# Chunk 0 by plain products, decay tables at the end of the cross stage, context sums split into 512-column pieces

**Profile.** The page is one execution under the profiler, slowest core; times in us unless marked ns, Lnnn a source line. Parts: engine busy times, 40 slices in busy tenths (PEclk is TensorE's granted clock), DMA queues, the critical chain, the costliest instruction groups (busy, mean ns, idle before and its releaser), DMA issues.

```text
span 1710.6 us, 47409 instructions
## 1 busy us (share of the span) xinstructions
PE 1566.7 (92%) x17740; PEld 1273.3 (74%) x17740; DVE 1420.7 (83%) x1868; ACT 1272.2 (74%) x3075; POOL 792.5 (46%) x696
## 2 busy tenths in 40 slices
PE   3999999999999999999999999999999597999998
PEld 2777778777787787777877778778778365777776
DVE  8589888998888898988899888988988646776765
ACT  3588888888888888888888888888888534655554
POOL 5365665655656556566565565655654100000000
PEclk9999999999999999999999999999999675999999
DMA  4156445444454454544544445445455670455551
GB/s 166 45 106 137 121 102 133 107 126 123 104 140 102 120 131 102 135 122 101 134 106 125 124 103 141 101 119 132 104 134 112 149 234 1 151 219 187 212 191 50
DMA packets 442403, 216.03 MB, mean 126 GB/s; under 512 B 416736, under 2 KB 422880, under 8 KB 435568
## 3 DMA queue, kind: packets, MB, share of 16 engines
q1 hardware_dynamic: 442064, 215.07, 46.8%
q10 hardware_dynamic: 288, 0.27, 0.1%
HBM read 111.96 MB, written 0.56 MB: 66 GB/s over the span
## 4 chain that ended last, share of the span: by engine, by line
PE 32%; ACT 21%; DVE 19%; issue 15%; POOL 11%; DMA 1%; ACTq 0%; DVEq 0%; SPq 0%; POOLq 0%
ACT prob L519 14%; PE ps_proj L1099 10%; PE ps_proj L1234 9%; POOL ctx_s L376 8%; DVE cmax L777 8%; PE ps_o L1257 4%; DVE nmax L784 4%; PE ps_s L1116 4%; ACT p_s L530 3%; POOL ctx_s L372 3%; DVE k_s L802 2%; DVE ps_proj L825 2%; ACT ctx_s L442 2%; PE ps_s L1190 1%; PE ps_proj L1170 1%
## 5 line engine op out<-in xcount | busy, mean ns | idle before, releaser
L1099 PE MATMUL ps_proj<-ctx_s,wk_s 128*128 128x256 f16 x4116 | 496.8, 274 | 91.1 <-POOL ctx_s L376 65.2
L1099 PEld LDWEIGHTS ps_proj<-ctx_s,wk_s 128*128 128x128 f16 x4116 | 382.3, 98 | 175.9 <-issue 99.9
L1099 PE MATMUL ps_proj<-wv_s,ctx_s 128*128 128x256 f16 x4116 | 489.8, 273 | 0.0
L519 ACT ACTIVATE prob<-ps_s,nmax 128x256 f32<-128x256 f32 x784 | 360.3, 473 | 101.6 <-DVE nmax L784 101.0
L1099 PEld LDWEIGHTS ps_proj<-wv_s,ctx_s 128*128 128x128 f16 x4116 | 388.2, 98 | 62.8 <-issue 19.4
L790 DVE SCALAR_TENSOR_TENSOR p_s<-prob,p_s 128x1024 f16<-128x1024 f32 x196 | 243.7, 1243 | 80.7 <-ACT p_s L530 80.7
L777 DVE TENSOR_REDUCE cmax<-ps_s 128x4 f32<-128x1024 f32 x196 | 238.6, 1217 | 36.6 <-PE ps_s L1116 36.6
L372 POOL TENSOR_TENSOR ctx_s<-ctx_f,ctx_s 128x512 f16<-128x512 f32 x48 | 57.3, 1193 | 380.1 <-ACT ctx_s L442 380.1
L530 ACT ACTIVATE p_s<-prob 128x1024 f16<-128x1024 f32 x196 | 207.5, 1059 | 6.6
L376 POOL TENSOR_TENSOR ctx_s<-t_f,ctx_s 128x1024 f16<-128x1024 f32 x96 | 202.0, 2123 | 0.0
L1234 PE MATMUL ps_proj<-x_s,wsp 128*128 128x256 f16 x1536 | 179.9, 274 | 4.2 <-issue 3.2
(11 more groups left out here) (156 smaller groups left out, 2016.4 us busy)
## 6 DMA issues: line engine op xcount, KB each, us to landing
ctx_f<-ctxt_dram SPq DMA_DIRECT2D x49, 1024.0 KB, 5.1
wst<-w_dram SPq DMA_DIRECT2D x96, 512.0 KB, 4.9
pt_s<-p_s SPq DMA_TRANSPOSE x392, 2.7
w_in_sb<-w_in_dram SPq DMA_DIRECT2D x1, 3072.0 KB, 10.9
tisa<-tisa_scores SPq DMA_DIRECT2D x3, 1024.0 KB, 14.5
w_f<-wk_dram SPq DMA_DIRECT2D x1, 1024.0 KB, 7.7
w_f<-wv_dram SPq DMA_DIRECT2D x1, 1024.0 KB, 11.5
w_f<-wq_dram SPq DMA_DIRECT2D x1, 1024.0 KB, 13.3
```

The lines of the kernel that those rows point to most:

```text
L519: ins = act.activation(prob[:, g % 2, (2 * b + r) * HC:(2 * b + r + 1) * HC], ps_s[:, b, r * HC:(r + 1) * HC], ACT.Exp, bias=nmax[odd][:, ...
L1099: ins = pe.matmul(ps_proj[:, bank(h, role), sub * QUARTER:(sub + 1) * QUARTER], lhsT, rhs, start=(fresh and sub == 0 and t == 0 and i == 0 ...
```

**Timings so far.**

| what | before |
| --- | --- |
| time, median of 3 runs (lowest, highest) | 1715.77 us (1711.92, 1716.0) |
| the profiled execution: its time, its span | 1712.28 us, 1710.6 us |
| TensorE matmul busy in the span | 1566.7 us (92%) |
| VectorE, ScalarE, GpSimd busy in the span | 1420.7, 1272.2, 792.5 us |
| from 880 to 1300 us of the span: TensorE, VectorE, ScalarE, GpSimd busy | 395.82, 375.54, 350.67, 256.20 us of 420 |
| from 16 to 50 us: TensorE, VectorE, ScalarE, GpSimd busy | 16.89, 29.39, 13.00, 19.47 us of 34 |

**Computes.**

```python
x = x + xattn(layernorm(x), ctx, ctx, Wq, bq, Wk, bk, Wv, bv)   # ctx: 25088 x 512
x = x + attn(layernorm(x), w_in, offsets, amplitudes, sharpness)
x = x + ffn(layernorm(x), Wg, W1, W2, W3)                        # 8 experts, top 2

def xattn(Q, K, V, ...):
    q, k, v = Q @ Wq.T + bq, K @ Wk.T + bk, V @ Wv.T + bv       # 8 heads of 64
    return softmax(q @ k.T / 8) @ v
def attn(...):
    bias[h, i, j] = sum_k amp[h, k] * exp(-abs(sharp[h, k]) * (off[h, k] - (i - j)) ** 2)
    return softmax(q @ k.T * scale + bias) @ v                   # 16 heads of 32
```

**Patch.** Chunk 0's K and V are formed by plain products of the four block pairs (8 products instead of 7, no sums, seeds or additions), from loads of wk and of chunk 0 that come in halves ahead of x. GpSimd forms the weight sums during chunk 0, and the eight matmuls of the identity with itself at the start are gone. The decay arguments, their exponentials and the table's product move to the last steps of the cross stage, and the table's store and diagonal loads stand behind the loop on the queue. In the loop, GpSimd forms the low parts of the context in seven operations of 512 columns instead of one of 512 and three of 1024, three in the first half of a step and four in the second, and each unit waits for its own block; ScalarE copies the first two context sums in the first half. The difference of the running maxima (`step_max`) moves from VectorE to GpSimd.

```diff
@@ queue of the sync engine @@
+            sp.dma_start(w_f[1][:, 0:2, :], wk[:, 0:2, :]).then_inc(wk_loaded[0], 16)
+            sp.dma_start(ctx_f[0][:, 0:2, :], ctxt[0][:, 0:2, :]).then_inc(first_loaded, 16)
+            sp.dma_start(w_f[1][:, 2:4, :], wk[:, 2:4, :]).then_inc(wk_loaded[1], 16)
+            sp.dma_start(ctx_f[0][:, 2:4, :], ctxt[0][:, 2:4, :]).then_inc(ctx_loaded[0], 16)
             sp.dma_start(stream[:, :, :], x.rearrange("a (t r) d -> t (a r) d", r=2)).then_inc(x_loaded, 16)
-            sp.dma_start(w_f[1][:, :, :], wk).then_inc(wk_loaded, 16)
-            load_chunk(0, 0)
...
-            sp.wait_ge(tisa_out, 1)
-            sp.dma_start(tisa_dram..., reli[0:H2, :].bitcast(F32)).then_inc(tisa_stored, 16)
...
             cross_steps(sp, step)
+            sp.wait_ge(tisa_out, 1)
+            sp.dma_start(tisa_dram..., reli[0:H2, :].bitcast(F32)).then_inc(tisa_stored, 16)
+            sp.wait_ge(tisa_stored, 16)
+            for i, (odd, m) in enumerate(((0, 0), (1, 0), (0, 1))):
+                diagonal = bass.AP(tisa_dram, odd * T + m, [[1, P], [2 * T, H2], [1, P]])
+                sp.dma_start(tisa[:, :, i, :], diagonal).then_inc(tisa_loaded, 16)
             sp.wait_ge(pv_done, CROSS_PV)
...
             load_piece(0, 0)
-            (the wait for the store and the three diagonal loads stood here)
@@ GpSimd @@
+            def ctx_lows(k, odd, blocks):
+                high, low = ctx_s[odd]
...
+                for n in blocks:
+                    if n in (0, 2):
+                        pool.wait_ge(ctx_high, 2 * k + 1 + n // 2)
+                    if n in (3, 5):
+                        pool.wait_ge(t_high, 2 * k - 1 + n // 5)
+                    pool.tensor_tensor(out=low[:, n, :, :], in0=sources[n], in1=high[:, n, :, :],
+                                       op=ALU.subtract).then_inc(ctx_low, 1)
             def ctx_parts(k, odd, half):
                 if half == 0:
                     ctx_sums(k, odd)
...
+                    ctx_lows(k, odd, (0, 3, 4))
                 else:
+                    ctx_lows(k, odd, (1, 5, 2, 6))
...
+            def step_max(c, half, odd):          # was VectorE's, behind its maxima
+                cols = slice(NB * half, NB * half + NB)
+                n = 2 * c + half
+                pool.wait_ge(nmax_done, NG * c + 2 * half + 2)
+                if after(c, -1):
+                    pool.wait_ge(alpha_done, n - 1)
+                pool.tensor_tensor(out=dmax[:, cols], in0=nmax[odd][:, cols], in1=nmax[1 - odd][:, cols],
+                                   op=ALU.subtract).then_inc(dmax_done, 1)
             def step(c, odd):
                 for h in range(2):
                     if exists(c, 2):
                         ctx_parts(c + 2, odd, h)
                     if exists(c, -1) and h == 0:
                         rescale(c - 1, 1, 1 - odd)
                     if exists(c, 0) and h == 1:
                         rescale(c, 0, odd)
+                    if exists(c, 0):
+                        step_max(c, h, odd)
+                    if isinstance(c, int) and c == LOOP_END and h == 0:
+                        pool.iota(reli...)
-            ctx_sums(0, 0)
+            weight_sums(0)
             weight_sums(1)
@@ ScalarE @@
             def ctx_highs(k, odd, half):
...
                 else:
                     act.activation(ctx_s[odd][0][:, 2, :, :], ctx_f[odd][:, 2:4, QUARTER:CH], ACT.Copy).then_inc(ctx_high, 1)
-                    for n in range(2):
-                        act.wait_ge(t_sum, 4 * k + 3 + n)
-                        act.activation(... t_f[:, 2 * n:2 * n + 2, :, :], ACT.Copy).then_inc(t_high, 1)
+                act.wait_ge(t_sum, 4 * k - 1 + half)
+                act.activation(... t_f[:, 2 * half:2 * half + 2, :, :], ACT.Copy).then_inc(t_high, 1)
@@ TensorE @@
-            for n in (1, 2):
-                for t in range(DT):
-                    pe.matmul(ps_proj[:, n, t * P:(t + 1) * P], ident[:, :], ident[:, :], ...)
...
+                if h == 0:
+                    pe.wait_ge(ctx_low, UNITS * k + n + 1)      # n: place of the unit in its order
                 if m == M1:
-                    if h == 0 and not first:
-                        pe.wait_ge(ctx_low, DT * (k + 1))
...
+            def plain(h, g):
...
+                for n in range(2):
+                    for t in range(DT):
...
+                        for i, (a, b) in enumerate(THREE):
...
+                            ins = pe.matmul(ps_proj[:, g, n * QUARTER:(n + 1) * QUARTER], lhsT, rhs,
+                                            start=(n == 0 and t == 0 and i == 0), stop=(n == 1 and t == DT - 1 and i == 2), ...)
+                ins.then_inc(unit_done, 1)
             def step(c, odd):
                 for h in range(2):
+                    if not after(c, 0):
+                        for g in range(NG):
+                            if h == 0 and g == 2:
+                                turn(0)
+                            plain(h, g)
+                        if h == 0:
+                            project_q()
+                    if isinstance(c, int) and c == NCH and h == 0:
+                        tisa_scores()
```

More of the change, by code:

```diff
@@ L130, in layer @@
         pt_s = sb("pt_s", [P, NG, 2, 8, P], F16, cross)
+        tisa_e = sb("tisa_e", [P, 2, 2 * T], F32, cross)
+        rel = sb("rel", [P, 2 * T], F32, cross)
+        reli = sb("reli", [P, 2 * T], I32, cross)
         cross.close()
@@ new lines, in ctx_highs, with weight_high @@
+                act.activation(ctx_s[odd][0][:, 3 + 2 * half:5 + 2 * half, :, :], t_f[:, 2 * half:2 * half + 2, :, :],
+                               ACT.Copy).then_inc(t_high, 1)
+            def weight_high(m, half):
+                w, high = w_f[1 + m], (wk_s, wv_s)[m][0]
+                if m:
+                    act.wait_ge(wv_loaded, 16)
+                else:
+                    act.wait_ge(wk_loaded[half], 16)
+                if half == 0:
+                    act.activation(high[:, 0, :, :], w[:, 0:2, 0:QUARTER], ACT.Copy, scale=W_SCALE).then_inc(w_high, 1)
+                    act.activation(a21_s(m, 0), w[:, 0:2, QUARTER:D], ACT.Copy, scale=W_SCALE).then_inc(w_high, 1)
+                else:
+                    for t in range(2):
+                        ins = act.activation(high[:, 1:3, t, :], w[:, 2 + t, :].rearrange("p (i d) -> p i d", i=2), ACT.Copy,
+                                             scale=W_SCALE)
+                    ins.then_inc(w_high, 1)
@@ new lines, in first_high, with plain_highs @@
+            def first_high(half):
+                act.wait_ge(ctx_loaded[0] if half else first_loaded, 16)
+                for j in range(2):
+                    ins = act.activation(ctx_s[0][0][:, PLAIN[half][j], :, :],
+                                         ctx_f[0][:, 2 * half:2 * half + 2, j * QUARTER:(j + 1) * QUARTER], ACT.Copy)
+                ins.then_inc(ctx_high, 1)
+            def plain_highs(h, g):
+                act.wait_ge(unit_done, 4 * h + g + 1)
+                if h == 0:
+                    ins = act.activation(k_s[0][0][:, g, :], ps_proj[:, g, :], ACT.Identity, bias=bk_s[:, g:g + 1])
+                else:
+                    ins = act.activation(v_s[0][0][:, g, :], ps_proj[:, g, :], ACT.Copy)
+                ins.then_inc(block_high, 1)
@@ L490, in block_highs @@
                 if which == C22:
-                    act.wait_ge(c22_done, g + 1)
+                    act.wait_ge(c22_done, g - 1)
                 else:
-                    act.wait_ge(unit_done, UNITS * g + {C11: 4, C12: 6, C21: 7}[which])
+                    act.wait_ge(unit_done, units_through(g) + {C11: 4, C12: 6, C21: 7}[which])
                 if h == 1:
@@ L559, in step @@
                         exps(c, 2 * h + 1, odd)
[L562 to L570, removed]
+                    if isinstance(c, int) and c == LOOP_END + 1:
+                        act.wait_ge(tisa_arg, h + 1)
+                        act.activation(tisa_e[:, h, :], tisa_e[:, h, :], ACT.Exp).then_inc(tisa_exp, 1)
+            for half in range(2):
+                weight_high(0, half)
+                first_high(half)
+            root(0)
+            act.wait_ge(bias_ready, 1)
+            for half in range(2):
+                weight_high(1, half)
             cross_steps(act, step)
@@ L678, in _, with weight_low @@
             link(dve.memset(l_acc[:, :], 0.0))
+            def weight_low(m, half):
+                w, (high, low) = w_f[1 + m], (wk_s, wv_s)[m]
+                if half == 0:
+                    dve.wait_ge(w_high, 3 * m + 1)
+                    dve.scalar_tensor_tensor(out=low[:, 0, :, :], in0=w[:, 0:2, 0:QUARTER], scalar=W_SCALE, in1=high[:, 0, :, :],
+                                             op0=ALU.mult, op1=ALU.subtract).then_inc(w_split, 1)
+                    dve.wait_ge(w_high, 3 * m + 2)
```

(97 more changed lines are left out.)

198 lines of the change are left out of this document (71 added, 127 removed).

**Estimate beforehand.** The prediction took TensorE to bound the chunk loop, with one regular hole waiting for GpSimd's last low part. Its sum was 1715.8 - 42 (loop) - 20 (start-up) + 2 (end) = about 1656 us, range 1632 to 1684.

**Effect.** Change in run time: -3.0%.

| what | before | after |
| --- | --- | --- |
| time, median of 4 runs each (lowest, highest) | 1713.85 us (1710.52, 1716.0) | 1663.34 us (1660.9, 1663.99) |
| ratio after to before, 95% interval | | 0.9704 [0.9683, 0.9726] |
| span of the profiled execution | 1710.6 us | 1661.3 us |
| TensorE, VectorE, ScalarE, GpSimd busy | 1566.7, 1420.7, 1272.2, 792.5 us | 1566.8, 1323.7, 1268.4, 822.6 us |

A forecast was written before the change was run, and what follows sets the result against it.

The forecast's parts named there:

- Start-up: Chunk 0's products without seeds: about 44 us, and 3 us until chunk 1's seed, 47 instead of 67, 20 us gained.
- The loop's size: Chunk loop: of TensorE's 1.4 us hole a chunk, 0.9 us is gained in 47 chunks, 42 us.
- The loop's mechanism: Chunk's first unit waits only for its own block, formed half a step earlier; VectorE loses the maxima's difference, 2.05 us there.
- What was given back: Loop: 0.5 us of 1.4 us a chunk lost again, with scores following the chain score, maximum, exponential, scores.
- The end: Cross stage's last steps: decay arguments, exponentials and table product lose 1 us, the queue 1 us; 2 us lost together.
- The queue: Behind the loop: the table's loads stand ahead of the first expert piece, 1 us lost.
- The rival, slower by a late step difference: Loop: GpSimd forms the difference late, ScalarE waits twice a chunk; 98 us against 85 gained, 1731 us; chance of slower 0.05.

**Why the prediction was right, and where its steps missed.**

The forecast was 1656 us (1632 to 1684) and the kernel took 1663.34 us, down from 1713.85 us. The direction and the range held. The main cause of the gain is the loop: up to chunk 46 each of 44 chunks takes 25.55 us instead of 26.45, 39.7 us together. GpSimd forms three instead of two low parts of the next chunk in the first half of a step, and all of them in pieces of 512 columns. So the parts behind its last wait for ScalarE take 3.4 us instead of 5.4, and TensorE's hole of 1.4 us ahead of each chunk is gone. Start-up gave 19.7 us, and 10.1 us went back behind chunk 46.

**The loop's size, forecast 42 us in 47 chunks, measured 39.7 us in 44.** The hole of 1.4 us ahead of each chunk closed as forecast, 0.5 us a chunk was to be given back, and 0.5 us was. That the term came so near is in part luck, as the next two steps show.

**The loop's mechanism, missed in part.** The forecast put the closing down to each unit waiting for its own block only, and counted the maxima's difference, taken off VectorE, as a help. With the wait for all parts restored alone the kernel took 1660.37 us, not slower; with the difference back on VectorE alone 1654.71 us, 8.6 us faster, so that step was a cost; with both back 1668.64 us, still 46 us below the kernel before. So neither step is needed for the loop's gain; the order and the size of the pieces give it. With both of those steps back and the old order too, the kernel took 1730.97 us, 62 us more, and TensorE stood idle about 1.7 us again ahead of a chunk, since five pieces then follow each other in the second half of a step, behind ScalarE's copy. With both steps back and pieces of 1024 columns in the new order it took 1707.57 us, 39 us more, with a different hole: 1.2 us a chunk for the exponentials. The small pieces in the old order made the median chunk longer than in the kernel before (26.84 against 26.47 us), the large ones in the new order hardly shorter (26.41 us); the small pieces in the new order took 25.50 us. So both are needed where the first unit waits for all parts, and neither of them is in the forecast's sum by its own name. Whether the forecast's step, each unit waiting for its own part, would have closed the hole in the old order stays open: no run has it, and the trace of the kernel before speaks for it, since the parts of the first three units were ready ahead of the hole.

**What was given back, missed in place.** The forecast saw it in the chain of scores, maxima and exponentials. It is at a chunk's fifth unit instead: the low part of the probabilities took 2.38 us beside one of GpSimd's sums where it takes 1.22 us alone, the addition behind it came late, and TensorE waited 27.6 us in 46 chunks, 0.6 us each. Against that stand waits of 0.2 us for the exponentials, 7.8 us in 43 times in the kernel before, which are gone. With the sums cut to 8 columns, so that most of their work is left out and their values are stale, that wait was 2.1 us and the loop 39.8 us shorter. The cause, that GpSimd and VectorE hold each other up, was named; the operation was another.

The Trainium skill says in "GPSIMD Engine Reference", section "1. Specifications", that GpSimd's SBUF interfaces are shared with VectorE, with contention for VectorE's instructions that have two SBUF inputs. The trace agrees: the merge of the maxima and the low part of the probabilities stretch beside GpSimd, and V's low part, which has one input in PSUM, took 681 ns with and without the sums, also where it ran beside a piece of GpSimd (two in 1.27 us from 889.99 us).

**Start-up, forecast 20 us, measured 19.7 us.** Chunk 1 was to begin at 44 us (the forecast's own terms add up to 43) and to lose 3 us; it began at 43.62 us and lasted 4.0 us longer than before. The products without seeds run in one stretch from 13.69 us, where the kernel before stood 15.20 us. What the forecast had no term for: 7.6 to 9.0 us of this need the own-block waits, by the two pairs of runs that differ in them alone (difference on VectorE, on GpSimd). With the wait for all parts chunk 1 stands 7.49 us for GpSimd, whose parts come late behind the weight sums. How the rest divides between the plain products and the decay table's move out of the start-up was read from the traces alone, and no run tells them apart.

**The end, forecast 2 us lost, measured 10.1 us.** This is the term that was mis-sized. The decay arguments and the table in the cross stage's last steps were taken for 1 us. The two chunks where VectorE forms the arguments took 1.8 us longer than before, and another 1.8 us were lost from there to the projection's start; no run leaves this work out, so that it is the cause is read from the trace alone. The queue was taken for 1 us and cost 6.0 us: the first expert piece now lands behind the 3 MB of table loads, ScalarE's copies of K and Q stand behind that piece in program order, the first scores wait 2.65 us, and behind that hole TensorE, whose granted clock was 0.56 of full speed from 1340 to 1346 us, takes 6.22 us for eight matmuls that take 3.70 us otherwise. With the piece ahead of the table in the queue the kernel took 1656.14 us, 7.2 us less, and the eight matmuls 3.70 us at a granted clock of 1.00.

On the queue, the Trainium skill says in "DMA: Bandwidth & Descriptors", section "Two DMAs through the same engine are not ordered", that within one queue of one DMA engine descriptors start in order. The trace agrees: issued behind the table at 1317.06 us, the piece was used from 1331.77 us on; issued first, at 1308.25 us, it was used from 1315.03 us on, 6.8 instead of 14.7 us later.

**The rival, slower by a late step difference.** It did not come: in the kernel after the difference takes 0.2 us on GpSimd, and the loop is faster than before. But the move was no gain either, as the 1654.71 us with the difference back on VectorE show.

**What to carry to other kernels.**

When one engine prepares blocks for another and the consumer stands idle for the last of them, look at when the blocks are formed before splitting the wait: here a new order of forming was enough to close it. The finer waits paid at start-up, and in the loop they saved 4 us with the maxima's difference on VectorE and cost 10 us with it on GpSimd. Work for GpSimd in short operations, where VectorE has small operations on a critical chain beside it: a merge of 128x4 values waits for the end of GpSimd's current operation, so the length of that operation is its price. Short operations alone were no gain, though: in the old order they made a chunk 0.37 us longer. A load that moves ahead of another in one queue delays what its consumer holds back in program order, and that is to be followed as far as the next product.

**What the runs showed of the hardware that was not expected.**

- A VectorE operation of 128x8 values with both inputs in SBUF took 0.17 us alone, 1.08 us beside GpSimd's pieces of 512 columns and 2.05 us beside those of 1024: it ended when the piece did.
- VectorE's subtraction of 128x1024 values from SBUF took 1.22 us alone and 2.38 us when it began together with a GpSimd sum. With the maxima's difference on VectorE and the wait for all parts it ran at 1.21 us and the small merge ahead of it took 1.22 to 1.33 us instead: of the two neighbours one pays, by about the same 1.1 us, and which one it is moves with the phase. This may be why two edits, each of which made the loop faster alone, did not do so together; no run isolates that.
- After a hole of 2.65 us TensorE ran eight matmuls in 6.22 us instead of 3.70 us, at a granted clock of 0.56: most of the stretch at the level of 1.2 GHz instead of 2.4. A wait of 2.10 us in chunk 1 was followed in the same way by 24 matmuls in 4.46 instead of 2.79 us. With the slow stretch behind them these two holes cost about twice their length. Not every one does: after one of 2.37 us ahead of chunk 1 in the kernel before, and after one of 2.18 us in the last steps of the run with the sums cut, the granted clock stayed at 1.00.
